# Reordering two half-batches of work behind an LSTM loop: later slots for one half, four filler matmuls for the other

## The chip, the cores and the metric

The kernel runs on all 8 cores of one Trainium2 chip. Each core has its own 4 of the 32 sequences, with no traffic between cores. Each core has five engines with queues of their own: TensorE (PE in the rows; PEld is its weight load), VectorE (DVE), ScalarE (ACT), GpSimd (POOL) and SyncE (SP), which wait for each other by semaphores. The metric is device time in microseconds of the slowest core, median of the runs.

## The reference

The state `x` has shape 32 x 64 x 128 (batch, time, channels). It goes through four pairs of layers, each of them `x = x + layer(layernorm(x))`:

```
x += L0_xattn(norm(x), ctx)    # attention, 16 heads
x += L0_ffn(norm(x))           # low-rank feed-forward
x += L1_xattn(norm(x), ctx)    # LSTM over the 64 steps, with attention in every step
x += L1_ffn(norm(x))           # mixture of 8 experts, one per token, and a shared one
x += L2_xattn(norm(x), ctx)    # mLSTM in parallel form, then a norm per head
x += L2_ffn(norm(x))           # quantised linear, convolution over 3 steps, silu, quantised linear
x += L3_xattn(ctx, ctx, norm(x), mask)   # sampled attention: 5 sampling points per head
x += L3_ffn(norm(x))           # mixture of 8 experts, two per token, and a shared one
```

## The kernel before

The state lies in SBUF with channels on the partitions and the core's 4 x 64 = 256 tokens in the columns. The program is raw: every engine's instructions are written out in one order by generators, and each instruction waits for semaphores. Within an engine nothing overtakes.

The LSTM loop has 64 steps, each a chain over all engines. The layers behind it are cut into two halves of the time axis. The first half (`c == 0`, steps 0 to 32) has its stages laid into the gaps of the later steps of the loop. The second half (`c == 1`, steps 33 to 63) can only begin when the loop has ended. The place in the program where the loop ends, near 346 us, is called the seam here. What the first half has not finished at the seam is done behind it, next to the second half:

- its quantised linear layer's end: transposes of `b_hq` (L1585), ScalarE's copy of them to `b_hqt` (L1633), four matmuls (L1591) and the addition to `x` (L1614)
- its norm 7, of the kind `lnc`: centring matmul L197, square L214, variance matmuls L201, VectorE's L223, a chain of GpSimd instructions L234 to L239 for the reciprocal root, spreading matmuls L209, copy L216, product L228
- its sampled attention `d7_*`: projections L1723, L1724, L1726, index arithmetic on VectorE (L1786 to L1801), turning L1732, and then ten chunks. A chunk is spread matmuls L1764, ScalarE's L1870 (absolute value), VectorE's L1833, and sampling matmuls L1749. All chunks of the first half use one PSUM bank for L1764, so each waits for the L1870 of the one ahead. Five chunks make half of the heads: `scores` (L1810 to L1815) follow, ScalarE's copy L1860 and exponential L1863, then `weighted` (L1821 to L1826, five instructions). At the end come the transpose L1778, copy L1877, output matmul L1780 and addition L1847.

The second half does, in this order: norm 4 (`ln`: centring L160, square L172, variance L164, root L174, reciprocal L177, product L182), the first mixture (router L943, gates L988, weight spreading L969, up L997, down L975, tanh L1076, products L1036 and L1039, turning L958, addition L1066), norm 5, the mLSTM (gates L1348, scores L1357, L1371, L1377, picks L1387, sums L1398, normaliser L1442), the norm per head (the heads norm), norm 6, the quantised layer with the convolution (transposes L1550, largest value L1529, L1555, copy L1621 to `b_xqt`, up L1562, copies L1625, middle tap L1628, the two other taps L1604 and L1606 on VectorE, tanh L1631, silu L1609, transposes L1575 and on), norm 7 and its own sampled attention, and then both halves together the last mixture.

ScalarE keeps one table of functions at a time. A square root (L174) and an exponential or tanh (L1460, L1863, L1076) are in different tables, and a load (ACT_TABLE_LOAD in the rows) stands ahead of the first that needs another. Copies, squares and absolute values need none.

`l_fill(n)` issues n matmuls of 128x384 bf16 whose result nobody reads (L808). They keep TensorE working. The second half's quantised layer has eight of them ahead of its transposes L1575 (four behind a wait for the copies L1625, and four behind a wait for the convolution).

The order of the two halves behind the seam comes from numbers. Each generator yields a unit number ahead of a piece of work. `side_by_side` takes the piece with the lowest slot on each engine. The second half's unit u has slot 3u. The first half's rest has the slots in the table `AFTER` (keys: thirds of a step past the loop's end), and its sampled attention has `sampled_slot(u)`. In the table, keys 0 and 1 are VectorE's rounding of `b_hq`, 2 its transposes and copy, 3 the four matmuls and the addition, 4, 5 and 8 the three parts of norm 7.

Of the kernel before, what the change touches and what calls it, by code (L numbers as in the profile page):

```python
# [78 lines left out]
def build(nc, w, mask, out):  # L79
    ctx = ExitStack()  # L80
    with ctx:
# [36 lines left out]
        def done(c, stage):  # L118
            if stage < 3:
                return 2 * c + stage  # L120
            order = (0, 3), (0, 4), (0, 5), (1, 3), (0, 6), (1, 4), (1, 5), (1, 6)
            return 7 + order.index((c, stage))
# [29 lines left out]
        def ln_index(c, which):  # L152
            if (c, which) == (0, 4):
                return 12
            if (c, which) == (1, 0):
                return 11
            return 7 + 5 * c + which

        def ln_tensor(pe, h, n, src, cols, centre="centre", mean="mean", alone=False):
            nc.tensor.matmul(ps[:, LNB, 0:cols], v[centre], src, start=True, stop=True).then_inc(ln_centred, 1)  # L160
            yield h + 1
            if alone:
                l_fill(1)
            nc.tensor.matmul(ps[:, LNB, 256:256 + cols], v[mean], ln_q[:, 0:cols], start=True, stop=True).wait_op(ln_squared, n + 1, GE).then_inc(ln_var, 1)  # L164
            if alone:
                l_fill(3)
                pe.wait_ge(ln_std, n + 1)
                l_fill(5)
# [26 lines left out]
        def lnc_tensor(pe, u, n, src, cols, centre="centre", mean="mean", groups=1):  # L195
            size, bank = cols // 2, lnc_bank(n)
            nc.tensor.matmul(ps[:, bank, 0:cols], v[centre], src, start=True, stop=True).then_inc(ln_centred, 1)  # L197
            yield u["v"]
            pe.wait_ge(ln_squared, n + 1)
            for i in range(2):  # L200
                mm = nc.tensor.matmul(ps[0:size, bank, 256 + groups * i:256 + groups * i + groups], ln_q[:, cut(i, size)], v[mean][:, 0:128:128 // groups],  # L201
                                      start=True, stop=True)
            mm.then_inc(ln_var, 1)
            yield u[1]
            pe.wait_ge(ln_std, n + 1)
            for i in range(2):
                for g in range(groups):
                    y = lnc_y[0:size, groups * i + g:groups * i + g + 1].broadcast_to([size, 128 // groups])
                    mm = nc.tensor.matmul(ps[cut(g, 128 // groups), bank, 256 + size * i:256 + size * i + size], y, ident[0:size, 0:size], start=True, stop=True)  # L209
            mm.then_inc(lnc_spread, 1)  # L210
# [594 lines left out]
        def l_fill(count):  # L805

            for _ in range(count):
                nc.tensor.matmul(ps[:, SC, 128:128 + FILL], l_fill16[:, 0:128], l_fill16[:, 0:FILL], start=True, stop=True)  # L808
# [1071 lines left out]
        def width(c, second):  # L1880
            r0, r1 = (RANGE_B if second else RANGE_A)[c]
            return r0, r1, B * (r1 - r0)
# [4 lines left out]
        SAMPLED, NORM8, ROUTE8 = 0, 0, 2  # L1887
# [63 lines left out]
        def later_tensor(pe, c):  # L1951
            a0, a1, na = width(c, False)
            r0, r1, _ = width(c, True)
            u = UNITS[c]

            def norm(stage, which, src, cols, *weights):
                yield u[stage][0] if c == 0 else u[stage]["at"]
                if which == 2:
                    pe.wait_ge(l5_h_ready, c + 1)
                else:  # L1960
                    pe.wait_ge(x_done, done(c, (3, 4, None, 5, 6)[which]))
                if c == 0:
                    yield from lnc_tensor(pe, u[stage], ln_index(c, which), src, cols, *weights, groups=NH if which == 2 else 1)
                else:
                    yield from ln_tensor(pe, u[stage]["at"], ln_index(c, which), src, cols, *weights, alone=which == 4)

            yield from norm("norm4", 0, x_bt[:, :, a0:a1], na)
            if c == 0:
                yield u["mix4"]["first"]
                yield from ms_tensor(pe, u["mix4"])  # L1970
            else:
                yield u["mix4"]["at"]
                yield from mx_tensor(pe, u["mix4"]["at"], c, False)
            yield from norm("norm5", 1, x_bt[:, :, a0:a1], na)
            yield u["lstm5"]["gates"]
            yield from l5_tensor(pe, u["lstm5"], c)
            yield from norm("heads5", 2, l5_h[:, 0:na], na, "headcentre", "headmean")
            yield from norm("norm6", 3, x_bt[:, :, a0:a1], na)
            yield u["ffn6"]["first"]
            yield from b6_tensor(pe, u["ffn6"], c)  # L1980
            yield from norm("norm7", 4, x_bt[:, :, r0:r1], NB)
# [123 lines left out]

        def sampled_slot(unit):

            return 5 * (unit - SAMPLED) + 15

        def beside_slot(unit):  # L2110
            return 3 * unit
# [26 lines left out]
        def afterwards(rest, sampled):  # L2138

            for third in rest():  # L2140
                yield AFTER[third - 3 * T]
            for unit in sampled:
                yield sampled_slot(unit)

        AFTER = {0: 1, 1: 2, 2: 4, 3: 7, 4: 8, 5: 10, 8: 13}

        def in_order(unit):
            return unit
# [188 lines left out]
def build_program():  # L2337
    nc = bass.Bass("TRN2", target_bir_lowering=False)
    w = {n: nc.dram_tensor("in_" + n, (128, sum(c for _, _, c in parts)), F32, kind="ExternalInput").ap() for n, parts in PACKS.items()}
    mask = nc.dram_tensor("in_mask", (128, T), I32, kind="ExternalInput").ap()  # L2340
    out = nc.dram_tensor("out_x", (D, TOK), F32, kind="ExternalOutput").ap()
    build(nc, w, mask, out)
    return nc
# [20 lines left out]
```

## Time and profile before

| | us |
|---|---|
| runs of the kernel (three) | 510.63, 512.03, 513.22 |
| their median | 512.03 |
| the profiled execution, its own time | 512.46 |
| its span on core 2, the slowest | 510.9 |
| spans of the eight cores | 505.5 to 510.9 |
| TensorE busy | 402.8 (79%) |
| VectorE busy | 275.9 (54%) |
| ScalarE busy | 165.6 (32%) |
| GpSimd busy | 57.4 (11%) |

Busy time is the share of the span in which the engine executes. The span runs from the first instruction to the last; the time has some 1.6 us around it. The clock of a stretch is the mean granted TensorE clock, 1.0 for 2.4 GHz and 0.5 for 1.2 GHz.

### The profile page before, as it was taken

Reading aid. Unit: us, or ns where it says so; the run is one execution under the profiler, and the core shown is the slowest. Engines: PE = TensorE matmul, PEld = TensorE weight load, DVE = VectorE, ACT = ScalarE, POOL = GpSimd, SP = SyncE. Lnnn points to the kernel's source line nnn. Section 1 sums busy time; section 2 is a strip of 40 time slices with the busy share of each in tenths; the row PEclk is TensorE's granted clock in tenths of the full one; section 3 lists DMA queues with packets and bytes.
Section 4 is the critical chain, followed back from the end, with each engine's and each line's share of the span. In section 5 each row is a group of like instructions: output and inputs, shape, how many; then the busy total and the mean of one; then the engine's idle time right before and its main releaser. Section 6 shows DMA issues by size and latency. Waiting matters only on the chain.

```text
span 510.9 us, 18284 instructions; the slowest of 8 cores (505.5 to 510.9 us)
## 1 busy us (share of the span) xinstructions
PE 402.8 (79%) x7787; PEld 267.6 (52%) x7787; DVE 275.9 (54%) x1066; ACT 165.6 (32%) x587; POOL 57.4 (11%) x183
## 2 busy tenths in 40 slices
PE   3567978898788888799989888877797646767697
PEld 2455455554445454566665544435676534444475
DVE  2312555556665656667754655664363474474454
ACT  2034343322443332333332322433133432443011
POOL 1630014131111024200020011000000000000000
PEclk9995697857999897989985777995696556777699
DMA  7100233333320000000000000000000000000000
GB/s 230 60 4 1 82 115 109 90 91 96 92 65 3 1 3 4 3 2 3 4 3 3 3 3 1 3 4 0 2 1 1 2 1 0 1 3 2 0 1 11
DMA packets 3825, 14.04 MB, mean 27 GB/s; under 512 B 544, under 2 KB 672, under 8 KB 3488
## 3 DMA queue, kind: packets, MB, share of 16 engines
q1 hardware_dynamic: 3744, 12.87, 8.6%
q8 instruction: 62, 1.02, 0.8%
q14 instruction: 19, 0.16, 0.1%
HBM read 12.73 MB, written 0.13 MB: 25 GB/s over the span
## 4 chain that ended last, share of the span: by engine, by line
PE 49%; DVE 26%; ACT 15%; issue 8%; DMA 2%; POOL 0%; SPq 0%; POOLq 0%; DVEq 0%
PE ps L808 6%; PE ps L814 5%; PE ps L825 4%; PE ps L845 4%; ACT l_p L879 4%; PE ps L293 3%; PE ps L988 3%; DVE l_pt L868 3%; PE ps L997 2%; DVE l_uv L859 2%; ACT l_tt L875 2%; PE ps L975 2%; DVE l_ct L861 2%; DVE l_tt L860 2%; ACT l_tc L877 2%
## 5 line engine op out<-in xcount | busy, mean ns | idle before, releaser
L808 PE MATMUL ps<-l_fill 128*128 128x384 bf16 x229 | 61.2, 389 | 1.8 <-DVE m_l L1244 1.3
L879 ACT ACTIVATE l_p<-ps,l_nmax 128x65 f32<-128x65 f32 x64 | 20.3, 317 | 53.7 <-DVE l_nmax L866 53.5
L825 PE MATMUL ps<-l_cq,l_hm 128*4 128x64 f32 x512 | 20.7, 239 | 20.1 <-DVE l_hm L864 19.7
L859 DVE SCALAR_TENSOR_TENSOR l_uv<-l_tt 128x64 f32<-128x64 f32 x64 | 15.0, 234 | 38.0 <-ACT l_tt L875 37.8
L808 PEld LDWEIGHTS ps<-l_fill 128*128 128x128 bf16 x229 | 21.4, 110 | 22.8 <-issue 15.2
L882 ACT ACTIVATE l_y<-ps,l_rcp 128x32 f32<-128x32 f32 x64 | 18.4, 288 | 41.6 <-PE ps L845 39.9
L875 ACT ACTIVATE l_tt<-ps 128x96 f32<-128x96 f32 x64 | 16.1, 251 | 48.5 <-PE ps L814 48.0
L800 PE MATMUL ps<-pack_lstm,xn 128*4 128x128 f32 x512 | 30.2, 314 | 1.2 <-DVE xn L182 1.2
L814 PE MATMUL ps<-pack_lstm,l_attn 128*4 128x128 f32 x504 | 28.8, 306 | 2.5 <-DVE l_attn L871 1.5
L830 PE MATMUL ps<-pack_lstm,l_hm 128*32 128x128 f32 x512 | 30.4, 312 | 0.3 <-issue 0.3
L835 PE MATMUL ps<-pack_lstm,l_hm 128*4 128x128 f32 x504 | 29.2, 307 | 0.0
L867 DVE TENSOR_TENSOR l_ch<-l_cw,ps 128x256 f32<-128x256 f32 x64 | 27.0, 422 | 4.1 <-PE ps L830 4.1
L877 ACT ACTIVATE l_tc<-l_ct 128x4 f32<-128x4 f32 x64 | 13.1, 205 | 45.2 <-DVE l_ct L861 45.2
L866 DVE TENSOR_REDUCE l_nmax<-ps 128x1 f32<-128x65 f32 x64 | 14.4, 225 | 23.0 <-PE ps L825 22.4
L871 DVE STREAM_TRANSPOSE l_attn<-l_y 128x32 f32<-128x32 f32 x64 | 13.5, 211 | 21.4 <-ACT l_y L882 20.6
L177 DVE RECIPROCAL ln_r<-ln_r 128x124 f32<-128x124 f32 (+3 forms) x9 | 9.3, 1031 | 28.4 <-ACT ln_r L174 28.4
L845 PE MATMUL ps<-l_ch,l_pt 128*4 128x32 f32 x1024 | 20.6, 201 | 4.9 <-DVE l_pt L868 0.4
L234 POOL TENSOR_SCALAR lnc_y<-lnc_v 64x2 int32<-64x2 int32 (+3 forms) x9 | 1.7, 188 | 199.0 <-DVE lnc_v L223 199.0
L838 PE MATMUL ps<-l_sum,pack_lstm 128*4 128x1 f32 x512 | 13.8, 165 | 11.3 <-ACT l_p L879 11.2
L825 PEld LDWEIGHTS ps<-l_cq,l_hm 128*4 128x4 f32 x512 | 7.0, 84 | 29.2 <-DVE l_hm L864 28.5
L838 PEld LDWEIGHTS ps<-l_sum,pack_lstm 128*4 128x4 f32 x512 | 7.3, 85 | 27.8 <-ACT l_p L879 25.7
L1076 ACT ACTIVATE mx_th<-ps 128x248 f32<-128x248 f32 (+1 forms) x18 | 8.8, 487 | 39.8 <-PE ps L988 39.5
(377 smaller groups left out, 882.5 us busy)
## 6 DMA issues: line engine op xcount, KB each, us to landing
pack_moe<-in_moe SPq DMA_DIRECT2D x16, 433.0 KB, 3.7
pack_lstm<-in_lstm SPq DMA_DIRECT2D x1, 1634.5 KB, 13.6
pack_attn<-in_attn SPq DMA_DIRECT2D x1, 1048.5 KB, 8.5
pack_mid<-in_mid SPq DMA_DIRECT2D x2, 485.5 KB, 3.5
pack_mid<-in_mid SPq DMA_DIRECT2D x2, 485.0 KB, 3.7
pack_first<-in_first SPq DMA_DIRECT2D x1, 448.0 KB, 3.9
pack_ffn<-in_ffn SPq DMA_DIRECT2D x1, 402.5 KB, 9.3
out_x<-pack_first SPq DMA_DIRECT2D x1, 128.0 KB, 1.8
```

Source lines behind the costliest of these rows:

```text
L800: nc.tensor.matmul(g[32 * j:32 * j + B], xn[:, t:TOK:T], w_x[:, j, :], start=True, stop=False)
L808: nc.tensor.matmul(ps[:, SC, 128:128 + FILL], l_fill16[:, 0:128], l_fill16[:, 0:FILL], start=True, stop=True)
L814: mm = nc.tensor.matmul(g[32 * j:32 * j + B], l_attn[:, t - 1, 0:B], w_a[:, j, :], start=False, stop=True)
L825: mm = nc.tensor.matmul(score[32 * j:32 * j + B, 0:T], l_hm[:, cut(j, B)], l_cq[:, cut(j, T)], start=False, stop=True)
L830: mm = nc.tensor.matmul(hpart[t % 2][32 * b:32 * b + 32], l_h[:, b:b + 1].broadcast_to([128, 32]), v["wout_h"], start=True, stop=True)
L835: nc.tensor.matmul(g[32 * j:32 * j + B], l_h, w_h[:, j, :], start=False, stop=False)
L845: mm = nc.tensor.matmul(ctxt[t % 2][32 * j:32 * j + B], l_pt[:, 32 * k:32 * k + B], l_ch[:, k, cut(j, 32)], start=k == 0, stop=k == 1)
L859: nc.vector.scalar_tensor_tensor(l_uv[:, :, :], l_tt[:, 0:2, :], 1.0, l_tt[:, 2:5:2, :], ALU.add, ALU.mult).wait_op(l_tanh_ready, t + 1, G ...
L867: nc.vector.tensor_tensor(l_ch[:, :, :], l_cw[:, :, :], spread(hpart[t % 2], 1, 2), ALU.add).wait_op(l_hp_ready, t + 1, GE).then_inc(l_ch_ ...
L875: nc.scalar.activation(l_tt[:, 0:3, :].rearrange("p a b -> p (a b)"), gates_of(t)[:, 0:96], ACT.Tanh, scale=0.5).wait_op(l_gates_ready, t ...
L877: nc.scalar.activation(l_tc[:, :], l_ct[:, 0:B], ACT.Tanh, scale=0.5).wait_op(l_ct_ready, t + 1, GE).then_inc(l_tc_ready, 1)
L879: nc.scalar.activation(l_p[:, :], score, ACT.Exp, bias=l_nmax[:, :], accum_out=l_sum[:, :]).wait_op(l_max_ready, t + 1, GE).then_inc(l_exp ...
```

## The change

Four filler matmuls are put behind the variance matmul of the second half's norm 4. The first half's sampled attention gets slots that are 5 later, and four of the seven entries of the rest's table rise from 4, 7, 8, 10 to 7, 8, 10, 11, and the last from 13 to 17.

```
@@ later_tensor, in norm()
                 else:
                     yield from ln_tensor(pe, u[stage]["at"], ln_index(c, which), src, cols, *weights, alone=which == 4)
+                    if which == 0:
+                        l_fill(4)
@@ sampled_slot
-            return 5 * (unit - SAMPLED) + 15
+            return 5 * (unit - SAMPLED) + 20
@@
-        AFTER = {0: 1, 1: 2, 2: 4, 3: 7, 4: 8, 5: 10, 8: 13}
+        AFTER = {0: 1, 1: 2, 2: 7, 3: 8, 4: 10, 5: 11, 8: 17}
```

No instruction is removed, and only the fills are added. In the pieces of the order that follow, `b_` stands for the quantised layer, `d_` for the sampled attention, `mx_` for the mixture, `l_e` for the mLSTM's weights. A minus is the order before, a plus the order after.

TensorE at the seam, from the second half's norm 4:

```order
 L160 MATMUL ps<-pack_first 128x124
+L164 MATMUL ps<-ln_q,pack_first 128x124
+L808 MATMUL ps<-l_fill 128x384 x4
 L1585 MATMUL ps<-pack_first,b_hq 128x128 x4
-L164 MATMUL ps<-ln_q,pack_first 128x124
 L1591 MATMUL ps<-b_hqt,pack_mid 128x128 x4
-L197 MATMUL ps<-pack_first 128x128
 L943 MATMUL ps<-pack_moe,mx_xn 62x8 x2
 L988 MATMUL ps<-mx_xn,pack_moe 128x124 x2
+L197 MATMUL ps<-pack_first 128x128
```

L164 and the fills have moved ahead of the first half's transposes, and its centring L197 behind the first gate. Further on (not shown) L209 has moved behind the first down products, and L1723 and L1724 behind the first up product of the experts.

TensorE at the sums of the second half's mLSTM:

```order
 L1398 MATMUL ps<-l_e,l_ones 32x62 x4
 L1764 MATMUL ps<-d_ixt,d_sel 128x128 x4
-L1749 MATMUL ps<-d_kvb,shared 32x32 x16
 L1398 MATMUL ps<-l_e,pack_mid 32x62 x4
 L1398 MATMUL ps<-l_e,l_ones 32x62 x4
```

The first half's sixth sampling chunk no longer stands between the two halves of the sums; it follows them.

ScalarE in the second half's quantised layer, from norm 6's root:

```order
 L174 ACTIVATE ln_r<-ps,eps_ln 128x124
-L1870 ACTIVATE shared<-ps,pack_mid 128x512
+L1870 ACTIVATE shared<-ps,pack_mid 128x512 x2
+L1621 COPY b_xqt<-ps 128x124
+L1625 COPY b_u<-ps 128x4x31 x4
 L1860 COPY shared<-ps 128x320
 L1863 ACTIVATE d_sc<-d_sc 128x40
-L1621 COPY b_xqt<-ps 128x124
-L1625 COPY b_u<-ps 128x4x31 x4
 L1628 ACTIVATE b_h<-b_u,pack_mid 128x128 x4
+L1631 ACTIVATE b_th<-b_h 128x512
```

The copies L1621 and L1625 have moved ahead of the sampled attention's copy and exponential. The first half's other exponential, which stood ahead of the heads norm's root, now stands between that root and norm 6's.

VectorE behind the convolution:

```order
 L1604 SCALAR_TENSOR_TENSOR b_h<-b_u,pack_mid,b_h 128x128
 L1606 SCALAR_TENSOR_TENSOR b_h<-b_u,pack_mid,b_h 128x128
+L1821 TENSOR_REDUCE d_sum<-d_sc 128x8
+L1822 RECIPROCAL d_rcp<-d_sum 128x8
+L1823 TENSOR_TENSOR d_sc<-d_sc,d_rcp 128x40
+L1825 TENSOR_TENSOR shared<-shared,d_sc 128x320
+L1826 TENSOR_REDUCE d_ctok<-shared 128x64
 L1609 SCALAR_TENSOR_TENSOR b_h<-b_th,b_h 128x512
```

`weighted(1)` stood ahead of the convolution and now stands behind it. `weighted(0)` has moved in the same way from ahead of norm 6's reciprocal to behind its product, ahead of L1529.

TensorE in the same stage:

```order
 L1562 MATMUL ps<-b_xqt,pack_mid 128x124 x4
+L1749 MATMUL ps<-d_kvb,shared 32x32 x16
 L1778 MATMUL ps<-pack_first,d_ctok 128x128
-L1780 MATMUL ps<-d_ctx,pack_mid 128x128
 L808 MATMUL ps<-l_fill 128x384 x8
```

The last sampling chunk's L1749 now comes behind L1562. L1778, which waits for `weighted(1)`, is still ahead of the fills; L1780 has moved behind the transposes L1585.

## Rows read from the trace of the kernel before

**Rows 1.** The page: its first line, and shares of the chain that ended last.
```profile
span 510.9 us, 18284 instructions; the slowest of 8 cores (505.5 to 510.9 us)
...
PE 49%; DVE 26%; ACT 15%; issue 8%; DMA 2%; POOL 0%; SPq 0%; POOLq 0%; DVEq 0%
```

**Rows 2.** Two stretches: length; busy PE, PEld, DVE, ACT, POOL; clock; DMA share; GB/s.
```profile
350.00:358.00 8.00, 6.34 (x28) 5.20 (x28) 3.60 (x14) 3.46 (x5) 0.75 (x4) 0.50 0.00 0
366.00:374.00 8.00, 7.40 (x51) 6.32 (x51) 6.36 (x24) 1.75 (x5) 0.00 (x0) 0.90 0.00 0
```

**Rows 3.** Timeline at the seam: start, duration, engine, line, operation, idle before and its releaser.
```profile
347.65 0.27 ACT L172 ACTIVATE ln_q<-ps 128x124 f32<-128x124 f32 x1 [1.90 <-PE ps L160]
...
348.15 1.09 PE L1585 MATMUL ps<-pack_first,b_hq 128*128 128x128 f32 x4 [0.54 <-DVE b_hq L1539]
...
349.03 0.63 PE L164 MATMUL ps<-ln_q,pack_first 128*128 128x124 f32 x2
...
349.27 0.59 ACT L1633 COPY b_hqt<-ps 128x512 f32<-128x512 f32 x1 [1.35 <-PE ps L1585]
...
349.88 1.28 ACT L174 ACT_TABLE_LOAD   x1
...
350.00 2.05 PE L1591 MATMUL ps<-b_hqt,pack_mid 128*128 128x128 f32 x8 [0.34 <-ACT b_hqt L1633]
...
354.06 0.59 PE L943 MATMUL ps<-pack_moe,mx_xn 128*62 128x8 f32 x4
...
359.75 1.08 PE L209 MATMUL ps<-pack_first,lnc_y 64*128 64x64 f32 x4 [2.10 <-POOL lnc_y L239]
...
366.45 1.13 PE L988 MATMUL ps<-mx_xn,pack_moe 128*128 128x124 f32 x4
```

**Rows 4.** Timeline, TensorE where the mixture ends.
```profile
382.34 0.48 PE L160 MATMUL ps<-pack_first 128*128 128x124 f32 x2
```

**Rows 5.** Timeline of the second half's mLSTM sums and the normalizer.
```profile
399.56 0.43 PE L1398 MATMUL ps<-l_e,pack_mid 128*32 128x62 f32 x8 [0.85 <-DVE l_e L1437]
...
402.03 0.66 PE L1749 MATMUL ps<-d_kvb,shared 128*32 128x32 f32 x32 [1.29 <-DVE shared L1833]
...
402.45 0.44 PE L1398 MATMUL ps<-l_e,pack_mid 128*32 128x62 f32 x8
...
403.53 0.29 DVE L1442 TENSOR_TENSOR l_n<-l_n,l_en 128x124 f32<-128x124 f32 x1 [1.61 <-ACT l_n L1471]
```

**Rows 6.** Timeline around norm 6.
```profile
410.36 0.22 DVE L1821 TENSOR_REDUCE d_sum<-d_sc 128x8 f32<-128x40 f32 x1
...
411.61 0.70 DVE L1826 TENSOR_REDUCE d_ctok<-shared 128x64 f32<-128x320 f32 x1
...
412.21 0.36 ACT L174 ACTIVATE ln_r<-ps,eps_ln 128x124 f32<-128x124 f32 x1 [0.88 <-PE ps L164]
...
414.65 0.42 DVE L1529 TENSOR_REDUCE b_amax<-ps 62x2 f32<-62x256 f32 x1 [0.46 <-PE ps L1550]
```

**Rows 7.** Timeline of the second half's convolution stage.
```profile
417.27 0.43 ACT L1860 COPY shared<-ps 128x320 f32<-128x320 f32 x1 [3.94 <-DVE shared L1810]
...
419.15 0.24 ACT L1621 COPY b_xqt<-ps 128x124 f32<-128x124 f32 x1
...
419.54 2.04 PE L1562 MATMUL ps<-b_xqt,pack_mid 128*128 128x124 f32 x8 [2.11 <-ACT b_xqt L1621]
...
421.38 0.45 PE L1778 MATMUL ps<-pack_first,d_ctok 128*128 128x128 f32 x1
...
421.92 1.67 ACT L1628 ACTIVATE b_h<-b_u,pack_mid 128x128 f32<-128x128 f32 x4
...
425.85 0.69 DVE L1609 SCALAR_TENSOR_TENSOR b_h<-b_th,b_h 128x512 f32<-128x512 f32 x1 [0.70 <-ACT b_th L1631]
```

**Rows 8.** Timeline of the eight fills and the transposes behind them.
```profile
424.38 2.77 PE L808 MATMUL ps<-l_fill 128*128 128x384 bf16 x8
...
426.94 1.06 PE L1575 MATMUL ps<-pack_first,b_h 128*128 128x128 f32 x4
```

## The prediction

> **What bounds the kernel now.** I read the page first. The slowest core, core 2, spans 510.9 us, and every other number here is read on it. The chain that ended last gives 49% to TensorE, 26% to VectorE and 15% to ScalarE [rows 1]: no engine is full, and what counts is who waits for whom in each stage. The change touches nothing ahead of 347 us, so next I read stretches behind it with engine sums and granted clock. From 350 to 358 us the clock is 0.50 (1.2 GHz) with TensorE busy 6.3 of 8 us; between 366 and 374 it has come back to 2.4 GHz and TensorE is busy 7.4 of 8 [rows 2]. Then I read the timeline there, and what ended each idle time. There are three regimes: a seam (346 to 366), a mixture stage that fills TensorE (366 to 382), and the second half's stages of single waits (382 to 440), into whose gaps the first half's sampled attention is laid. In those, VectorE and ScalarE, which work in program order, decide.
>
> **The seam.** Before, ScalarE squares at 347.65, then stands until TensorE's L1585 is through and copies L1633 (0.59) at 349.27, and only behind that loads the square-root table (1.28) at 349.88 [rows 3]. After the change L164 follows the square at 347.96, the load begins there too, and root, reciprocal and product end 1.9 earlier (the load from 347.95 instead of 349.88): `mx_xn`, which L943 waits for, is ready near 350.9. But TensorE's queue does not let it be used. L164 (0.63) and four fills (eight of them stand 2.56 ahead of L1575 [rows 8], so 0.32 each, 1.28) push L1585 from 348.15 to 349.87, L1633 to 350.99 and L1591 from 350.00 to 351.7, where it takes 2.05 [rows 3]. L943 is queued behind it: 353.5 instead of 354.06. Gain 0.5.
>
> Norm 7's L201 now waits for its square behind the gate's tanh, and GpSimd's chain leads from there to L209, which TensorE waits 2.10 for [rows 3]. I follow it to 360.4 against 359.75, 0.6 later. But the first down products now stand ahead of L209, and L1723 and L1724 behind the first up product, so the third item's gate (366.45 before, behind L1726) starts at about 364.9, with L1726 (some 0.35) still owed. That is a lead of 1.2 us of 1.2 GHz time, 0.6 once the clock is up. VectorE's blocks of index arithmetic stall the mixture about as much at their new places. Its end is freed of one L1764 and L1749, but L1066 then queues behind the L1833 put ahead of it. I put norm 5's L160 at 382.0 against 382.34 [rows 4]. **Seam and mixture: -0.34.**
>
> **The middle.** Norm 5 keeps this lead, and the picks lose it: TensorE's queue takes one more L1764 and L1749 (0.66 [rows 5]) ahead of L1377 and the eight L1357 there. Then comes a real gain. The second half of the sums L1398 stood behind an L1749 that waited for VectorE's L1833 until 402.03, so it ran at 402.45, and L1442 at 403.53, though the first half had run at 399.56 [rows 5]. Now it comes 1.1 behind the first (one L1398 of 0.43 and 0.46 with its ones, one L1764 of 0.6, overlapped): 400.7, and L1442 the same 1.1 behind it: 401.8. **Gain 1.7 at the heads norm.**
>
> It is spent in two pieces. Before, the exponential L1863 sat ahead of the heads root, so one square-root table served that root and norm 6's: L174 at 412.21 follows L164 after 0.88 of idle, with no load [rows 6]. Now L1863 stands between the two, and exponential and root are each loaded once more. The exponential's load hides behind L1478 and L160; the root's (1.28) starts at the square's end and outlasts L164 by 0.4. L174 is at 410.95: gain left 1.26. Here the Trainium skill ("ScalarE: Activation LUTs", What ACT_TABLE_LOAD costs) says about 2.66 us per switch, with a drain. The row has 1.28 [rows 3] and I take it; by the page the sum would be up to 2.4 higher. Second piece: five VectorE instructions of `weighted(0)`, from L1821 at 410.36 to L1826's end at 412.31 (1.95), ran in the shadow of norm 6's square and root, and L1529 came at 414.65, as its input did [rows 6]. Now they stand between L182 and L1529, from 412.8 to 414.75. **The lead at L1529 is -0.1, a loss of 0.1.**
>
> **The tail.** Gain: the copy L1621 had its input when TensorE went idle at 417.43 (419.54 less 2.11) but stood behind L1860, a table load and L1863 until 419.15 [rows 7]. Now it stands ahead: 417.5, and L1562 starts at 417.9, 1.6 earlier.
> Loss one: the sampled stage's last L1749 is now behind all of L1562 (1.84 of queue, from 419.54 to 421.38). It runs at 419.75, its scores L1810 (estimated 0.5, as L1860 of the same 320 columns takes 0.43) at 420.45, L1860 at 420.95, the load from 421.4 to 422.7, L1863, and L1628, queued behind it, at 422.85 against 421.92 [rows 7]: 0.93 later.
> Loss two: `weighted(1)` (1.95 as above) now stands behind the four pairs of L1604 and L1606, whose end moves with L1628 from 425.15 (425.85 less 0.70) to 426.1. It runs to 428.05, and L1609 behind it starts then, against 425.85 [rows 7].
> Loss three: L1778 waits for `weighted(1)` and stands in TensorE's queue ahead of the eight fills. They began at 424.38 and lay in the shadow of L1609; now they begin at 428.3 and hold the queue 2.56 until 430.9, though L1609 is done at 428.75. L1575 starts at 430.9 against 426.94 [rows 8]. **Sum at L1575: +3.96.** With the fills covered as before it would be 428.9, +2.0.
>
> Behind L1575 the instructions are those of before; L1780 and L1847 move into gaps (L1633's copy; behind L1614). So +3.9 goes to the end. The profiled execution took 512.46 and gives 516.4; it stands 0.43 above the median of the runs shown, 512.03, which becomes 515.9. Some tenths come back where a core's clock returns a little sooner, so I take 515.7. The likeliest case's own range is 514.4 to 516.9: below, half of the fills are hidden; above, the seam gives nothing and the waits a little more.
>
> **Rivals.** *The clock returns earlier at the seam.* Before, TensorE stood 2.10 for L209 and ran on nearly without a pause until the clock rose behind 366 [rows 2, 3]. Now that pause is 0.6, the dense run starts at 360.4, and fills close the hole from 348.5. A rise three or four microseconds sooner saves half of that, 1.7. A first rise behind the fills that holds for some microseconds adds 1.2 to 1.8. Sum +0.4 to +2.2: 512.4 to 514.2, chance 0.25. Against it: 350 to 358 was 79% busy without a rise [rows 2]. The page "TensorE: Matmul & The Clock Gate" of the Trainium skill (Part 1) has activity release the throttle, which speaks for this case.
> *Other side: the clock comes up behind the fills, near 350.5, and stays.* At the 79% of [rows 2] TensorE works about 13.4 of the 17 us to 367 and would save half, 6.7; with +3.9 that is 509.2, faster. It decides from a rise ahead of the first gate (354) that outlives the wait for L209. Against it are that wait and the one for L1633. Chance 0.10.
> *The tail is shorter than I say:* the scores reach VectorE sooner or the fills lie in a shadow, and the sum is +1.5 to +2.3: 513.5 to 514.3. Chance 0.10.
>
> **Numbers.** Forecast 0.55, clock 0.25, tail 0.10, other side 0.10. The range 511.2 to 516.9 leaves out the other side and the forecast's upper tenth. A measurement here tells about 0.5% (2.6 us) from no change: below 509.5, above 514.6. Of the forecast 0.52 is slower and 0.03 same; of the clock and the tail 0.32 is same and 0.03 slower; the other side is faster.
>
> **What would show it.** Right: L943 behind L1591; L1442 about 1.7 earlier; a load for L1863 between the two roots; L1821 to L1826 right ahead of L1529; L1628 behind a load; L1778 waiting for L1826, and eight fills behind it that end after L1609. Wrong: a clock of 1.00 ahead of 363, or L1575 less than 2.5 later than before.

## The result, and the profile after

The changed kernel takes 510.31 us (median of 21 runs, 508.25 to 511.17) against 511.50 (21 runs, 509.85 to 513.62): ratio 0.9968, interval 0.9955 to 0.9981. That is 0.3% faster: small, but the interval leaves out 1. By the prediction's own measure (less than 0.5% tells nothing from no change) it counts as the same. The time is 5.4 us below the forecast of 515.7 and 0.9 below its range, 511.2 to 516.9. All ratios in this document compare runs in the faster of the program's two states alone, which leaves out two of the 12 runs of no_fills and one run of the kernel before beside norm7_half and root_half.

The cores of one execution reach the seam at times that differ by 5.5 us before and 6.3 us after, although the program ahead of the seam is the same, so every time called "behind the add" below is counted from the second half's add (VectorE L1997 before, L1999 after) on the same core. On core 2 the add starts at 346.34 before and at 341.99 after. Times within a kernel are all of its one profiled execution. The page and the chain, first line and shares as in [rows 1]:

```profile
span 507.2 us, 18294 instructions; the slowest of 8 cores (503.6 to 507.2 us)
...
PE 47%; DVE 27%; ACT 16%; issue 8%; DMA 2%; POOL 0%; POOLq 0%; SPq 0%; DVEq 0%
```

The shares of the chain have hardly moved and do not tell where the change acted. The timeline of the changed kernel, core 2, at the seam:

```profile
341.99 0.37 DVE L1999 TENSOR_TENSOR pack_first<-pack_first,l_attn 128x124 f32<-128x124 f32 x1
...
343.59 1.28 ACT L174 ACT_TABLE_LOAD   x1
...
347.31 2.05 PE L1591 MATMUL ps<-b_hqt,pack_mid 128*128 128x128 f32 x8 [0.77 <-ACT b_hqt L1633]
349.29 0.59 PE L943 MATMUL ps<-pack_moe,mx_xn 128*62 128x8 f32 x4
...
355.91 1.08 PE L209 MATMUL ps<-pack_first,lnc_y 64*128 64x64 f32 x4 [0.36 <-POOL lnc_y L239]
356.93 1.21 PE L988 MATMUL ps<-mx_xn,pack_moe 128*128 128x124 f32 x4
...
375.80 0.48 PE L160 MATMUL ps<-pack_first 128*128 128x124 f32 x2
```

L943 stands right behind L1591, 7.30 behind the add against 7.72 [rows 3], and L209 at 13.92 against 13.41; TensorE now waits 0.36 for it, not 2.10. On this core all is as worked out so far. But L160, where the mixture ends, is at 33.8 behind the add, against 36.0 [rows 4]. Three stretches of the same core show why (columns as in [rows 2]):

```profile
350.00:358.00 8.00, 6.87 (x29) 5.56 (x29) 2.63 (x12) 0.92 (x3) 1.70 (x9) 0.50 0.01 3
358.00:366.00 8.00, 8.00 (x55) 7.27 (x54) 4.97 (x17) 1.88 (x5) 0.00 (x0) 0.84 0.00 0
366.00:374.00 8.00, 6.69 (x55) 5.90 (x54) 5.54 (x20) 1.88 (x5) 0.00 (x0) 1.00 0.00 0
```

The clock came back to 2.4 GHz at 360.5, 18.5 behind the add; before, on this core, at 21.2, and over the eight cores between 21.1 and 28.1. On three cores of the changed kernel (1, 3 and 5) it came up twice. The first rise, at 4.2 to 4.4 behind the add, is right behind the fills and lasts until 11.0 to 11.2; there L943 stands at 6.3 or 6.4. Core 1, whose add starts at 342.55:

```profile
340.55:346.55 6.00, 4.80 (x38) 2.82 (x39) 4.07 (x12) 2.54 (x6) 0.00 (x0) 0.50 0.01 1
347.05:353.55 6.50, 4.36 (x34) 3.54 (x33) 2.82 (x14) 2.42 (x4) 1.28 (x7) 1.00 0.00 0
353.85:360.35 6.50, 5.90 (x24) 5.14 (x25) 1.67 (x6) 1.39 (x4) 0.26 (x2) 0.50 0.01 4
360.75:380.55 19.80, 15.84 (x209) 13.87 (x211) 11.87 (x38) 7.33 (x15) 0.00 (x0) 1.00 0.00 1
```

From there to L1575, the transposes behind the fills, core 2 does what was forecast. The rows that answer to [rows 5 to 8]:

```profile
394.29 0.44 PE L1398 MATMUL ps<-l_e,pack_mid 128*32 128x62 f32 x8
...
395.46 0.28 DVE L1442 TENSOR_TENSOR l_n<-l_n,l_en 128x124 f32<-128x124 f32 x1
...
401.06 1.28 ACT L1863 ACT_TABLE_LOAD   x1
...
403.37 1.28 ACT L174 ACT_TABLE_LOAD   x1
404.66 0.36 ACT L174 ACTIVATE ln_r<-ps,eps_ln 128x124 f32<-128x124 f32 x1
...
406.56 0.21 DVE L1821 TENSOR_REDUCE d_sum<-d_sc 128x8 f32<-128x40 f32 x1
...
407.81 0.70 DVE L1826 TENSOR_REDUCE d_ctok<-shared 128x64 f32<-128x320 f32 x1
408.42 0.40 DVE L1529 TENSOR_REDUCE b_amax<-ps 62x2 f32<-62x256 f32 x1
...
411.22 0.26 ACT L1621 COPY b_xqt<-ps 128x124 f32<-128x124 f32 x1 [3.01 <-PE ps L1555]
...
411.63 2.04 PE L1562 MATMUL ps<-b_xqt,pack_mid 128*128 128x124 f32 x8 [0.44 <-ACT b_xqt L1621]
...
415.29 1.28 ACT L1863 ACT_TABLE_LOAD   x1
...
416.73 1.65 ACT L1628 ACTIVATE b_h<-b_u,pack_mid 128x128 f32<-128x128 f32 x4
...
421.71 0.68 DVE L1609 SCALAR_TENSOR_TENSOR b_h<-b_th,b_h 128x512 f32<-128x512 f32 x1
421.94 0.45 PE L1778 MATMUL ps<-pack_first,d_ctok 128*128 128x128 f32 x1 [7.68 <-DVE d_ctok L1826]
422.28 2.72 PE L808 MATMUL ps<-l_fill 128*128 128x384 bf16 x8
424.80 0.89 PE L1575 MATMUL ps<-pack_first,b_h 128*128 128x128 f32 x4
```

L1575 is at 82.81 behind the add against 80.60 before: 2.2 later, not 3.96.

Behind L1575 comes a second surprise. Within the kernel before, cores 2 and 7 differ by 2.6 us there and not at all at the end. First core 2 (add at 346.34), then core 7 (add at 340.85): L1575, and VectorE's last add L1066.

```profile
426.94 1.06 PE L1575 MATMUL ps<-pack_first,b_h 128*128 128x128 f32 x4
...
508.35 0.42 DVE L1066 TENSOR_TENSOR pack_first<-ps,pack_first 128x256 f32<-128x256 f32 x1 [1.29 <-PE ps L975]
```
```profile
424.01 1.06 PE L1575 MATMUL ps<-pack_first,b_h 128*128 128x128 f32 x4
...
503.00 0.42 DVE L1066 TENSOR_TENSOR pack_first<-ps,pack_first 128x256 f32<-128x256 f32 x1 [1.29 <-PE ps L975]
```

That is 80.6 and 83.2 behind the add at L1575, and 162.0 and 162.2 at the end. The clock of both cores came up for the last time 140.7 behind the add. In the changed kernel the last rise is at 141.4 on core 2 and at 134.1 on core 1, and the ends are 162.7 and 158.5. One kernel of the experiments (no_fills) shows the tie best, as three of its cores have L1575 within 0.2 us of each other, at 82.0 to 82.2. Two stretches each, 134.7 to 137.7 and 138.2 to 141.2 behind the add, of cores 2, 1 and 5:

```profile
476.20:479.20 3.00, 3.00 (x15) 1.92 (x13) 1.80 (x3) 0.73 (x2) 0.00 (x0) 1.00 0.00 0
479.70:482.70 3.00, 3.00 (x14) 2.29 (x13) 1.80 (x5) 0.60 (x1) 0.00 (x0) 1.00 0.00 0
```
```profile
476.42:479.42 3.00, 3.00 (x7) 1.78 (x7) 1.10 (x3) 0.60 (x1) 0.00 (x0) 0.50 0.00 0
479.92:482.92 3.00, 3.00 (x15) 2.29 (x14) 2.21 (x4) 0.60 (x1) 0.00 (x0) 1.00 0.00 0
```
```profile
481.65:484.65 3.00, 3.00 (x8) 1.82 (x8) 0.96 (x3) 0.60 (x1) 0.00 (x0) 0.50 0.00 0
485.15:488.15 3.00, 3.00 (x9) 1.77 (x7) 0.69 (x1) 0.32 (x1) 0.00 (x0) 0.50 0.00 0
```

Their last rises are at 134.5, 138.0 and 141.5, and their ends at 159.0, 160.8 and 162.6: half of what separates the rises. Across kernels the tie is looser: last rises near 137 to 138 are followed by ends from 158.5 to 162.3.

### The profile page after: what moved, and what is told of

Same layout as the page of the kernel before. It is cut to its first block, busy times and chain, and to the rows that moved or that the text cites. A ratio compares the mean times of both kernels' runs of the same rounds, so it can differ in the third digit from the quotient of the medians.

```text
span 507.2 us, 18294 instructions; the slowest of 8 cores (503.6 to 507.2 us)
## 1 busy us (share of the span) xinstructions
PE 389.6 (77%) x7791; PEld 260.3 (51%) x7791; DVE 275.4 (54%) x1066; ACT 168.3 (33%) x589; POOL 57.2 (11%) x183
## 4 chain that ended last, share of the span: by engine, by line
PE 47%; DVE 27%; ACT 16%; issue 8%; DMA 2%; POOL 0%; POOLq 0%; SPq 0%; DVEq 0%
PE ps L808 5%; PE ps L814 5%; PE ps L825 4%; ACT l_p L879 4%; PE ps L845 4%; PE ps L988 3%; DVE l_uv L859 3%; DVE l_pt L868 3%; PE ps L997 3%; ACT l_tt L875 3%; PE ps L293 2%; DVE l_ct L861 2%; ACT l_tc L877 2%; PE ps L975 2%; DVE l_nmax L866 2%
## 5 line engine op out<-in xcount | busy, mean ns | idle before, releaser
L808 PE MATMUL ps<-l_fill 128*128 128x384 bf16 x233 | 58.5, 371 | 2.5 <-DVE m_l L1244 1.3
L808 PEld LDWEIGHTS ps<-l_fill 128*128 128x128 bf16 x233 | 20.9, 106 | 22.1 <-issue 13.9
L882 ACT ACTIVATE l_y<-ps,l_rcp 128x32 f32<-128x32 f32 x64 | 18.4, 288 | 39.7 <-PE ps L845 38.7
L800 PE MATMUL ps<-pack_lstm,xn 128*4 128x128 f32 x512 | 28.8, 300 | 1.2 <-DVE xn L182 1.2
L830 PE MATMUL ps<-pack_lstm,l_hm 128*32 128x128 f32 x512 | 28.9, 298 | 0.3 <-issue 0.3
L877 ACT ACTIVATE l_tc<-l_ct 128x4 f32<-128x4 f32 x64 | 13.2, 205 | 45.2 <-DVE l_ct L861 45.2
L835 PE MATMUL ps<-pack_lstm,l_hm 128*4 128x128 f32 x504 | 28.0, 293 | 0.0
L871 DVE STREAM_TRANSPOSE l_attn<-l_y 128x32 f32<-128x32 f32 x64 | 13.5, 211 | 21.2 <-ACT l_y L882 20.5
```

The lines of the kernel that those rows point to most:

```text
L800: nc.tensor.matmul(g[32 * j:32 * j + B], xn[:, t:TOK:T], w_x[:, j, :], start=True, stop=False)
L830: mm = nc.tensor.matmul(hpart[t % 2][32 * b:32 * b + 32], l_h[:, b:b + 1].broadcast_to([128, 32]), v["wout_h"], start=True, stop=True)
L835: nc.tensor.matmul(g[32 * j:32 * j + B], l_h, w_h[:, j, :], start=False, stop=False)
```

## The experiments

In the table L943, L1066 (the second half's, the last of the mixture) and L1575 are means over the eight cores of one profiled execution, in us behind the add, and so is the end (start of the last L1066). The rise is that after which the clock stays up through the mixture's end, from the first core to the last; it is called the lasting rise. Each kernel's ratio is against runs of the kernel before on the same chip.

| kernel | L943 | rise | L1066 | L1575 | end | ratio and interval |
|---|---|---|---|---|---|---|
| before | 7.7 | 21.1-28.1 | 36.4 | 81.7 | 162.2 | 1 |
| the change | 6.9 | 17.9-21.7 | 33.0 | 82.7 | 161.0 | 0.9968 (0.9955-0.9981) |
| after_again | 6.8 | 17.8-21.0 | 32.6 | 82.3 | 160.3 | 0.9982 (0.9963-1.0000) |
| no_fills | 6.0 | 17.9-21.3 | 32.6 | 82.1 | 160.5 | 0.9999 (0.9976-1.0023) |
| fills_only | 7.4 | 21.7-24.9 | 35.8 | 81.3 | 159.7 | 0.9972 (0.9948-0.9997) |
| seam_only | 6.9 | 17.8-24.4 | 34.3 | 79.7 | 159.7 | 0.9920 (0.9903-0.9937) |
| slots_only | 7.7 | 20.9-22.8 | 34.9 | 84.8 | 162.3 | 1.0000 (0.9978-1.0021) |
| norm7_half | 6.6 | 17.6-19.7 | 32.7 | 82.4 | 161.5 | 1.0027 (1.0005-1.0048) |
| root_half | 7.3 | 18.7-22.1 | 34.7 | 84.7 | 162.1 | 0.9995 (0.9975-1.0015) |
| seam_filled | 7.0 | 17.8-24.5 | 34.4 | 79.6 | 159.6 | 0.9966 (0.9947-0.9986) |
| slots_filled | 7.7 | 21.1-21.9 | 35.1 | 85.1 | 162.8 | 1.0012 (0.9993-1.0032) |
| late_tail | 6.7 | 17.8-18.6 | 32.3 | 77.2 | 156.4 | 0.9906 (0.9876-0.9936) |
| late_from_15 | 7.2 | 17.9-21.0 | 33.3 | 80.2 | 160.0 | 0.9950 (0.9927-0.9973) |
| tail_no_fills | 6.9 | 17.7-21.0 | 33.0 | 80.5 | 160.2 | 0.9957 (0.9937-0.9977) |
| late_no_fills | 6.0 | 17.6-21.4 | 32.5 | 77.3 | 157.0 | 0.9926 (0.9897-0.9954) |
| late_hole | 6.5 | 17.6-18.6 | 32.0 | 77.1 | 155.6 | 0.9881 (0.9854-0.9908) |

### What brought the clock back

My first theory was that the fills do, with the new order at the seam; the rival, the order alone.

no_fills, the change without `l_fill(4)` in `norm`: 

> The change without its four fills behind L164. Mine (the clock at the seam): the profile after the change has L1066 of the second half 3.7 us earlier than before, counted from the half's add, because TensorE's clock came back earlier; the fills close the hole ahead of L1585, so without them the clock should rise as before (24 to 25 us behind the add), L1066 comes back to within 1 us of before, the tail's loss of 4.1 between the mixture and L1575 stays, and the run takes 1.5 to 3.5 us more than the changed kernel, 512 to 514. Rival (the new order alone feeds the clock): without the fills L943 comes 1.28 earlier, the clock rises as in the changed kernel, and the time is that of the changed kernel or up to 1 us less, 509.3 to 510.5.

512.53 us. My theory fell: L1066 is as early as with the fills, and the lasting rise too. The rival was right on the clock, not on the time, which is that of the kernel before.

fills_only, the kernel before with only that `l_fill(4)`: 

> The kernel before with nothing but the four fills behind L164. Mine: if the fills bring the clock back, L1066 is 2 to 3.5 us earlier than before and nothing is lost in the tail, so 508 to 509.5. Rival (the new order is what feeds the clock, the fills only hold the queue): L943 comes 1.0 to 1.3 later, the clock rises as before, and the time is 511.5 to 513.

511.56 us. All eight cores had a short first rise (between 4.3 and 9.2 behind the add); the one that lasts stays in the range of before, and L1066 gained 0.6. L943 is 0.3 earlier, not later as the rival had it. The time lies in the rival's range, yet it is 0.3% under that of the kernel before (0.9972, and the interval leaves out 1), and cannot be told from the change's. The end is 2.4 earlier, of which the mixture shows 0.6.

seam_only:
```diff
-            return 5 * (unit - SAMPLED) + 20
+            return 5 * (unit - SAMPLED) + 15
```


> The seam's table and the fills, with the sampled units at their old slots (15 in place of 20), so the mixture keeps its two L1764 and one L1749 and the tail its old order. Mine: the gain at L1066 (3.7) comes from the seam and stays nearly whole (3 to 3.7), neither the gain of 1.6 at the heads norm nor the losses behind it are there, and L1575 is 3 to 3.7 earlier than before: 507.8 to 508.8. Rival (the mixture is shorter because two L1764 and an L1749 have left it, not because of the clock): L1066 is less than 1.5 earlier and the time 510 to 511.5.

508.84 us. L1066 gained 2.1, which lies between the two; L1575 gained 2.0. Three cores have a first rise, and their lasting one at 17.8 to 18.1; the five without have it at 21.7 to 24.4.

slots_only: the kernel before with `+ 20`, the old `AFTER` and no fills. 

> The kernel before with nothing but the sampled units' slots at 20 in place of 15: the seam keeps its old order and has no fills. Mine: L1723 and L1724 no longer stand behind L209 in the wait for d_xn (0.68 of idle in the run with the seam's table alone), the dense stretch behind L209 runs on, and the clock rises 3 us or more sooner, at about 18 to 19 behind the add in place of 21 to 25; with the two L1764 and the L1749 that leave the mixture L1066 comes 2.0 to 3.5 earlier than before; the heads norm gains 1.6 and the tail loses 5.7; L1575 is 0.5 to 2 later than before, 512 to 514. Rival (the earlier clock needs the seam's new order): L1066 is 0.5 to 1 earlier, L1575 3 to 4 later, 514.5 to 516.

511.58 us. The rise is at 20.9 to 22.8, earlier than on the five cores of before that had it at 24.8 or later, but neither the slots alone nor, on cores without a first rise, the table with fills bring it to 18.5. L1066 gained 1.5. L1575 is 3.1 later, the end is not.

norm7_half and root_half split the table, on top of slots_only:
```diff
-        AFTER = {0: 1, 1: 2, 2: 4, 3: 7, 4: 8, 5: 10, 8: 13}
+        AFTER = {0: 1, 1: 2, 2: 4, 3: 7, 4: 10, 5: 11, 8: 17}   # norm7_half
+        AFTER = {0: 1, 1: 2, 2: 7, 3: 7, 4: 8, 5: 10, 8: 13}    # root_half
```


> The sampled units' slots at 20 and, of the seam's table, only norm 7's part (its L197 behind the first up product, its L209 behind the first down product; entries 4, 5 and 8), with L1585, L164 and ScalarE's root in the order of before and no fills. Mine: the lasting rise comes from L209 behind L975 and L969, with L1723 and L1724 right in the dense stretch behind the third up product; so it comes at 18.4 to 18.7 behind the add in cores whose clock fell 2.0 to 2.2 ahead of it, 21 in those where it fell 2.8 or 2.9 ahead, L1066 at 33.2 to 34.2. Rival (the root's part brings it, by a product that starts 1.7 earlier): the rise at 21 to 22 as with the slots alone, L1066 at 34.9.

> The sampled units' slots at 20 and, of the seam's table, only the root's part (L164 ahead of L1585, the root ahead of the copy L1633), with norm 7 where it was and no fills. Mine: L943 comes 0.3 to 1.3 earlier, L209 hardly moves (it waits for GpSimd's chain), the rise stays at 21 to 22, L1066 is 0 to 1 earlier than the 34.9 with the slots alone. Rival (this part brings the rise): the rise at 18 to 19, L1066 at 33.5 or less.

512.95 and 511.50 us. With norm 7's part all eight cores rise at 17.6 to 19.7 and L1066 is at 32.7; with the root's part seven of eight stay at 21.2 to 22.1.

Cores of one kernel differ by when their clock had fallen ahead of the add, so like must be set beside like. The lasting rise by the time from that fall to the add (cores that fell over 4 us ahead are left out; a star marks cores that had a first rise):

| kernel | fell 1.8 to 2.2 ahead | 2.4 to 2.7 | 2.8 to 3.0 |
|---|---|---|---|
| before | 25.3 | 21.2-28.1 | 21.1 |
| fills_only | 21.7-22.1* | 24.8-24.9* | |
| slots_only | 21.7-21.9 | 21.4 | 20.9-21.0 |
| root_half | 21.8-22.1, one 18.7 | 21.2-21.4 | |
| norm7_half | 18.3-18.7 | 18.0 | 17.6 |
| the change | 18.4-18.7, one 21.7 | 17.9-18.0* | 21.0 |
| seam_only | 21.7-22.1 | 17.8-18.1* | 24.4 |
| seam_filled | 18.4 | 17.8-18.0* | 24.4-24.5 |

On top of the slots, norm 7's move brings the rise forward in every group, and the root's part does in one core of eight. Norm 7's move without the slots and without fills was not run, so it is not shown that it needs the slots: seam_only, which has it with the root's part and the fills, has the early rise only behind a first rise, and seam_filled has it with two fills in place of the slots, on the cores of the first column. In the last column norm7_half is earlier than the change itself.

norm7_half is 0.3% slower than before, with L1066 3.7 earlier and the end 0.6 earlier in its profile. The spans of its runs say where that lies: averaged over cores they are 0.2 us below those of the kernel before, and the slowest core's are 1.3 above. So the cores lie further apart; why is not known.

Two kernels then put fills where TensorE stood. seam_filled is seam_only with `l_fill(2)` ahead of L1723 in `d7_tensor`; slots_filled is slots_only with `l_fill(6)` ahead of norm 7's wait in `lnc_tensor`.

> The seam's table and fills with the sampled units at their old slots, and two fills (0.64) more right behind L209, in the 0.68 in which TensorE waits for d_xn ahead of L1723. Mine (it takes both to bring the lasting rise forward: the short wait ahead of L209 and no hole behind it): in cores without the first rise the clock rises at 18.4 to 18.7 behind the add in place of 21.7 to 22.1, L1066 comes at 33.7 to 34.0 in place of 35.2, and the time is 0.5 to 1.5 us below the 508.8 of the same kernel without the two fills. Rival (the earlier rise of the changed kernel comes from the L1764 and L1749 that left the mixture, or from what stands there instead): the rise stays at 21.7 or later, L1066 at 35.2, no gain.

> The kernel before with the sampled units' slots at 20, and six fills (1.92) right ahead of L209, where TensorE stands 2.10 for GpSimd's chain. Mine: with that wait filled the clock rises at 18 to 19 behind the add in place of 21.0 to 21.9 (a rise before that is possible too), L209 stays at 13.4, and L1066 comes at 33.0 to 33.5 in place of 34.9; the end 0 to 1.5 us earlier than without them, 510.5 to 512. Rival (fills of this kind do not count towards the clock as the matmuls do, or the seam's new order is needed for another reason): the rise stays at 21 or later and L1066 at 34.9.

509.66 and 512.34 us. The wait that seam_filled covers, in seam_only's timeline (TensorE, core 7, add at 340.29):

```profile
354.21 1.08 PE L209 MATMUL ps<-pack_first,lnc_y 64*128 64x64 f32 x4 [0.35 <-POOL lnc_y L239]
355.97 0.80 PE L1723 MATMUL ps<-d_xn,pack_mid 128*128 128x128 f32 x2 [0.68 <-DVE d_xn L228]
```

Two stretches each, 12 to 18 and 19 to 21 us behind the add, of seam_only (core 7), seam_filled (core 1), slots_only (core 6) and slots_filled (core 3); the clocks of these four cores had all fallen 2.1 or 2.2 us ahead of the add:

```profile
352.29:358.29 6.00, 4.83 (x19) 3.94 (x19) 0.85 (x4) 0.85 (x3) 0.98 (x6) 0.50 0.00 1
359.29:361.29 2.00, 2.00 (x10) 1.67 (x10) 1.75 (x8) 0.38 (x1) 0.00 (x0) 0.50 0.00 0
```
```profile
352.99:358.99 6.00, 5.52 (x21) 4.08 (x21) 0.85 (x5) 0.85 (x3) 0.97 (x6) 0.50 0.01 1
359.99:361.99 2.00, 2.00 (x18) 1.82 (x16) 1.89 (x8) 0.38 (x1) 0.00 (x0) 1.00 0.00 0
```
```profile
352.09:358.09 6.00, 4.60 (x18) 3.85 (x19) 1.19 (x4) 0.64 (x2) 0.75 (x4) 0.50 0.01 4
359.09:361.09 2.00, 2.00 (x10) 1.67 (x9) 0.61 (x2) 0.74 (x2) 0.00 (x0) 0.50 0.00 0
```
```profile
354.58:360.58 6.00, 5.95 (x23) 4.16 (x22) 1.19 (x4) 0.64 (x2) 0.75 (x4) 0.50 0.02 4
361.58:363.58 2.00, 2.00 (x10) 1.67 (x9) 0.61 (x2) 0.75 (x2) 0.00 (x0) 0.50 0.00 0
```

The two fills do bring seam_only's rise from 21.8 to 18.4 on these cores, with L1066 at 33.9 as expected. Three others of seam_filled, which had fallen 2.8 or 2.9 ahead, still rose at 24.4 or 24.5, as seam_only's one such core did, and the time did not improve on seam_only's. The six fills ahead of L209 made TensorE busy for 5.95 of 6 us and brought nothing: here I was wrong and the rival right. I can say which edits move the rise, not what in the work before it does.

### The tail

late_tail keeps the seam and the early sampled units, and puts the late ones back:
```diff
-            return 5 * (unit - SAMPLED) + 20
+            return 5 * (unit - SAMPLED) + (20 if unit < 12 else 15)
```


> The changed kernel with the sampled units from the third-last chunk on at their old slots (20 below unit 12, 15 from it on). Mine: it keeps the seam's 3.7 and the 1.6 at the heads norm, and has neither the root's second table load, nor weighted(0) ahead of L1529, nor L1628 behind a load, nor weighted(1), L1778 and the eight fills ahead of L1575: L1575 4.5 to 5.3 earlier than before, 506.2 to 507.2. Rival (the tail's loss is what any lead there meets, because other work is due at its own time): L1575 no more than 1 us earlier than before and the time 509.5 to 511.

507.31 us. L1575 is 4.5 earlier than before and 5.5 earlier than in the changed kernel: the loss is the tail's order. Some 0.8 of the 5.5 is another mix of cores: like for like it is 4.7 (76.7 against 81.4 on cores with a first rise, 78.1 against 82.8 on those without one and the lasting rise near 18.5). The gain at the heads norm, which I expected to keep, is not kept: L1442 is 1.6 earlier from L160 on, but the heads norm's own L160 stands 1.2 longer behind it, as one more L1764 and L1749 are ahead of it in TensorE's queue. From L1066 to L1575 late_tail takes 44.9 against 45.2, so nearly all of its lead is the mixture's. Its rows again read as [rows 7, 8] (core 0; the add is at 345.91), with L1628 2.4 behind L1562, L1609 in the shadow of the fills and L1575 at 76.6 behind the add:

```profile
415.10 2.04 PE L1562 MATMUL ps<-b_xqt,pack_mid 128*128 128x124 f32 x8 [2.11 <-ACT b_xqt L1621]
...
417.49 1.67 ACT L1628 ACTIVATE b_h<-b_u,pack_mid 128x128 f32<-128x128 f32 x4
...
421.42 0.69 DVE L1609 SCALAR_TENSOR_TENSOR b_h<-b_th,b_h 128x512 f32<-128x512 f32 x1 [0.69 <-ACT b_th L1631]
...
422.51 1.06 PE L1575 MATMUL ps<-pack_first,b_h 128*128 128x128 f32 x4
```

late_from_15 is the same with `unit < 15`. 

> The changed kernel with only the last sampled units (15 and on: the last scores, exponential, weighted(1), L1778) at their old slots. Mine: the loss of weighted(0) and of the root's load stays (L1529 at 66.4 behind the add, as in the changed kernel), and the three losses behind it go, L1529 to L1575 takes the 12.3 of before in place of 16.4, and L1575 comes at 78.7 against 82.8; the time 507.5 to 509.5. Rival (those losses overlap with one that remains, so that the old order gives back only part): L1575 at 80.5 to 82, 509.5 to 510.5.

509.37 us. L1575 is at 80.2, between the two theories. Behind L1562 the steps are those of before, but L1621 stands behind L1860, the load and L1863 again (72.4 behind the add in place of 69.1, means over the cores), so part of what the losses give back goes there.

tail_no_fills takes the eight fills ahead of L1575 out of `b6_tensor`. 

> The changed kernel without the eight fills that stand ahead of L1575 in the tail. Mine (they hold the queue behind L1778, which waits for weighted(1)): L1575 starts when L1609 is through, 1.9 to 2.1 earlier than in the changed kernel (80.7 to 80.9 behind the add), and the time is 508.5 to 509.5 if what follows keeps its clock. Rival (the fills buy the clock for L1575, L1585 and L1591): L1575 starts 2 earlier, but the three groups take 1 us or more longer at 1.2 GHz, and the time is within 0.5 us of the changed kernel, or above it.

509.99 us. L1575 is 2.2 earlier, as the third loss says, and the end 0.8; the ratio cannot be told from the change's, so on the time the rival was right and my 508.5 to 509.5 was not. Most of the lead at L1575 is again gone at the end.

### The fills, and a faster version

late_no_fills is late_tail without the seam's fills; late_hole is late_tail with `l_fill(2)` more for the first half ahead of L1591, in `b6_tensor`. after_again is the changed kernel.

> The version with the late units at their old slots, without the four fills at the seam. Mine, revised by the last runs (the fills do not bring the lasting rise: without them it also came at 18 to 19): without them L943 comes at 6.0 behind the add and L1066 at 32.4, against 31.8 in a core that has the first rise and 33.1 in one without; L1575 at 77.4; the time 506.5 to 508.5, within 1 us of the version with fills. Rival (the fills' first rise is worth its 1.5 us in most cores): 1.5 us or more slower than the version with fills.

> The version with the late units at their old slots, and two more fills (0.64) between L1585 and L1591, in the 0.77 in which TensorE waits for the copy L1633. Mine: the first rise (in five of eight cores before, at 4.2 behind the add) comes in all or nearly all cores, L943 at 6.3, L1066 at 31.8, and the slowest cores end 1 to 4 us sooner: 504.5 to 506.5. Rival (the first rise is decided ahead of L1585 and the hole behind it has no part): the same split over the cores, 506.5 to 508.

> The changed kernel itself, beside the others on one chip. Mine: L1575 0.7 later than before and the end within 0.5 us of before counted from the half's add, 0.5 to 1.5 us earlier where a core gets the first rise; the ratio 0.995 to 0.999, and by its profile again both kinds of core, those with L943 at 6.3 and those with 7.3 behind the add. Rival (the first comparison was the luck of one set of runs): the ratio within 0.001 of 1.

508.49, 505.64 and 510.54 us. With the six fills seven of eight cores had a first rise at 4.2 to 4.9 (late_tail five, after_again four, the change three) and L943 at 6.3 or 6.4, as I had expected of late_hole. late_no_fills, at 508.49, lies at the upper edge of my range, and neither theory is told from the other by it. late_hole is the fastest, 1.2% under the kernel before (505.64 against 511.81). Its interval and those of late_tail and late_no_fills overlap, so what the fills are worth of that is not settled. after_again repeats the change's small gain, 0.2%, with an interval that reaches 1.

Which cores have the first rise is not chance alone. In the seven kernels with L164 and four fills in this order (the change, after_again, seam_only, seam_filled, late_tail, late_from_15, tail_no_fills) all 21 cores whose clock had fallen 2.4 to 2.7 us ahead of the add have it, and none of the 35 others. The two fills more of late_hole give it to the four cores that fell 1.9 to 2.1 ahead as well: these end at 155.2 to 155.3, where late_tail's three such cores end at 159.4 to 159.5.

## Why the prediction was wrong

**The seam** was right on five cores of eight. On core 2 L943 is 0.42 earlier (said 0.5) and L209 0.51 later (said 0.6). On the three cores with a first rise L943 is 1.4 earlier; the prediction had that only in its rival on the clock.

**The mixture's term, -0.34, is the step that failed.** It held the clock's return to be nearly that of before, and it put almost nothing on the sampled work that left the mixture. On core 2 the term was -2.2. The rise came 2.7 earlier, worth by estimate half of that, 1.35, as matmuls take half as long behind it (L988 1.21 at 1.2 GHz, 0.61 at 2.4). The rest is there without an earlier rise: the changed kernel's core 0 rose at 21.0, nearly as core 2 before (21.2), and its L1066 is at 34.3 against 35.4. slots_only's core 1, which also rose at 21.0, has it at 34.7, so some 0.7 of the 1.1 comes with the slots alone. Over all cores the term was -3.5 (36.4 to 33.0), as five of eight had risen at 24.8 or later before: I had read one core, which was an early one.

The rival "the clock returns earlier" was right on the sign and on the saving at the mixture: it put the sum at +0.4 to +2.2, and core 2 measured +2.2 at L1575. Its time, 512.4 to 514.2, was still too high, for the reason below. I gave it 0.25, because 79% busy had not brought a rise [rows 2], and busy share turned out to say little either way. It named the fills and the shorter pause ahead of L209 as the cause. Without the fills the lasting rise is as early; the pause filled without norm 7's move (slots_filled) brings nothing; norm 7's move on top of the slots brings it. Of my two signs of being wrong, L1575 less than 2.5 later came about. A clock of 1.00 ahead of 363 came about by the trace's own time (360.5), but only because this core's add was 4.35 earlier; 363 is 16.7 behind the add of before, and counted so only the first rise of three cores was that. The Trainium skill ("TensorE: Matmul & The Clock Gate", Part 1) has activity release the throttle. In slots_filled TensorE was busy 5.95 of 6.00 us without a rise, so busy time as the profile counts it did not foretell the rise here.

**The middle and the tail** were right, on core 2 to 0.3 us a step, and the three steps from L1562 to L1575 are the same within 0.02 us on all eight cores. From L160 to L1442 19.66 against 21.19: a gain of 1.5 (said 1.7). L1442 to the root 9.20 against 8.68: the second load, 0.5 (said 0.4). Root to L1529 3.76 against 2.44: 1.3 (said 1.36). L1529 to L1562 3.21 against 4.89: a gain of 1.7 (said 1.7). L1562 to L1628 5.10 against 2.38: 2.7 (said 2.5). L1628 to L1609 4.98 against 3.93: 1.05 (said 1.3). L1609 to L1575 3.09 against 1.09: 2.0 (said 1.8). Together +4.4 from L160 to L1575, where the ledger has +4.3. The root's table load shows 1.28, begins 0.03 behind the square's end and has the root 0.01 behind it, so the row was the right price here, not the 2.66 of the Trainium skill ("ScalarE: Activation LUTs", What ACT_TABLE_LOAD costs).

**"So +3.9 goes to the end" failed as well.** The step took the stretch behind L1575 to be as long as before because its instructions are. Core 2's +2.2 at L1575 was +0.6 at the end; the mean over cores went from +1.0 to -1.2, and slots_only's +3.1 to +0.1. The instructions are all but the same, but the clock's rises are not, and within one kernel the end moves by half of what the last rise moves (no_fills: rises at 134.5, 138.0 and 141.5, ends at 159.0, 160.8 and 162.6, with the same L1575). What sets the last rise is not shown. The trace of before gave the warning already, in cores 2 and 7.

**What stays open:** what of TensorE's work brings a rise, and why seam_filled, no_fills and norm7_half take about 1 to 2 us more than their profiles suggest. The profiles are one execution each, with the mix of early and late cores that it happened to have, and the time is that of the slowest core.

## What to carry to other kernels

Where a stage runs at 1.2 GHz, read the clock's rises and falls on every core before pricing a move: here the rises of one kernel spread over 7 us, and a term taken from one core was -0.34 where the mean of the cores was -3.5. Compare cores of the same kernel that differ at a milestone, to see how much of a lead or a delay reaches the end. When a shift of one schedule constant moves a whole chain, split it: here the early part was a gain in the mixture and the late part a loss of 5 us, and a bend at one unit kept that gain without the loss.

## What the runs showed of the hardware

TensorE stayed at 1.2 GHz through a long stretch with hardly a pause. slots_filled, core 3, from 11.3 to 21.8 us behind the add:

```profile
353.85:364.35 10.50, 10.45 (x42) 8.00 (x41) 3.01 (x10) 1.39 (x4) 1.12 (x6) 0.50 0.01 2
```

It was busy 10.45 of 10.50 us, and the rise came only at 21.8. In seam_filled, busy 5.52 of 6, it had come at 18.4. And the instant at which a core's clock fell ahead of the add goes with the later rises. In the changed kernel the cores that fell 1.8 to 2.1 us ahead of it rose at 18.4 to 18.7, those that fell 2.2 and 2.9 ahead at 21.7 and 21.0, and the three that fell 2.5 or 2.6 ahead had the first rise, at 4.2 to 4.4, and the lasting one at 17.9 or 18.0.
